# Attention and mixture-of-experts block: three instruction blocks joined into one, and the v projections of four batches made inside the attention of the first

**Profile.** The page is one execution under the profiler, slowest core; times in us unless marked ns, Lnnn a source line. Parts: engine busy times, 40 slices in busy tenths (PEclk is TensorE's granted clock), DMA queues, the critical chain, the costliest instruction groups (busy, mean ns, idle before and its releaser), DMA issues.

```text
span 1290.8 us, 19975 instructions
## 1 busy us (share of the span) xinstructions
PE 1241.1 (96%) x7964; PEld 486.4 (38%) x7964; DVE 470.8 (36%) x1306; ACT 1065.1 (83%) x935; POOL 97.0 (8%) x108
## 2 busy tenths in 40 slices
PE   8779999999999999999999999999999999999997
PEld 5422223223323322323232323232323656666664
DVE  4302003222322332232232314222232687767765
ACT  5579999999999999999999999999998343433332
POOL 1000000000000100000000000000000121111111
PEclk9979999999999999999999999999999999999999
DMA  6505202311402131041123112212111233332430
GB/s 233 188 20 163 70 29 63 102 38 30 136 30 63 54 115 39 29 129 36 38 77 117 38 30 99 67 38 95 41 35 65 79 134 148 115 146 115 147 139 25
DMA packets 48385, 108.25 MB, mean 84 GB/s; under 512 B 7456, under 2 KB 26784, under 8 KB 46240
## 3 DMA queue, kind: packets, MB, share of 16 engines
q1 hardware_dynamic: 47136, 102.72, 24.2%
q10 hardware_dynamic: 1152, 4.19, 1.0%
HBM read 73.08 MB, written 33.82 MB: 83 GB/s over the span
## 4 chain that ended last, share of the span: by engine, by line
PE 53%; ACT 28%; issue 11%; DVE 2%; POOL 0%; POOLq 0%; ACTq 0%; DVEq 0%
ACT p_sb L911 28%; PE psum L837 19%; PE psum L820 11%; PE psum L1049 9%; PE psum L1071 7%; PE psum L1068 2%; PE psum L845 1%; PE psum L558 1%; PE psum L574 1%; DVE act_h L1158 1%; PE psum L1079 0%; DVE o_t L1166 0%; PE psum L551 0%; DVE st L588 0%; PE psum L567 0%
## 5 line engine op out<-in xcount | busy, mean ns | idle before, releaser
L911 ACT ACTIVATE p_sb<-psum 128x1536 f32<-128x1536 f32 (+1 forms) x683 | 919.6, 1617 | 10.7 <-PE psum L820 10.7
L837 PE MATMUL psum<-p_sb,v_w 128*32 128x512 f32 x4096 | 547.2, 606 | 0.1
L820 PE MATMUL psum<-q_sb,k_sb 32*128 32x512 f32 x2048 | 345.2, 497 | 31.5 <-ACT p_sb L911 22.8
L820 PEld LDWEIGHTS psum<-q_sb,k_sb 32*128 32x128 f32 x2048 | 128.9, 182 | 500.4 <-ACT p_sb L911 482.4
L1049 PE MATMUL psum<-parts,w_hi 128*128 128x512 f32 x384 | 178.6, 546 | 0.0
L1133 ACT ACTIVATE act_h<-psum 128x512 f32<-128x512 f32 x128 | 76.4, 597 | 122.0 <-PE psum L1049 120.3
L947 DVE COPY o_sb<-psum 128x512 f32<-128x512 f32 x64 | 44.3, 692 | 360.8 <-PE psum L837 360.8
L1071 PE MATMUL psum<-act_h,e 128*128 128x512 f32 x256 | 130.9, 594 | 1.0 <-DVE act_h L1158 0.8
L837 PEld LDWEIGHTS psum<-p_sb,v_w 128*32 128x32 f32 x4096 | 80.6, 108 | 126.9 <-issue 125.9
L1049 PEld LDWEIGHTS psum<-parts,w_hi 128*128 128x128 f32 x384 | 71.0, 189 | 71.1 <-issue 67.6
L950 DVE RECIPROCAL r_sb<-psum 128x16 f32<-128x16 f32 x64 | 16.5, 258 | 219.3 <-PE psum L845 219.3
(11 more groups left out here) (101 smaller groups left out, 718.7 us busy)
## 6 DMA issues: line engine op xcount, KB each, us to landing
q_sb<-q_rows SPq DMA_DIRECT2D x32, 512.0 KB, 3.6
qk_all<-comb_rows SPq DMA_DIRECT2D x8, 2048.0 KB, 7.3
q_rows<-parts SPq DMA_DIRECT2D x24, 512.0 KB, 5.0
k_rows<-parts SPq DMA_DIRECT2D x24, 512.0 KB, 5.0
k_sb<-k_rows SPq DMA_DIRECT2D x128, 96.0 KB
q_sb<-comb_rows SPq DMA_DIRECT2D x8, 1024.0 KB, 4.4
k_sb<-comb_rows SPq DMA_DIRECT2D x8, 1024.0 KB, 6.6
x_sb<-in_xT ACTq DMA_DIRECT2D x8, 512.0 KB, 5.9
```

Of the source, the lines that this page charges most:

```text
L820: mm = pe.matmul(psum[:, i % (2 * TRIPLE)], k_sb[rows, u, t * P:(t + 1) * P].bitcast(F32R), q_sb[rows, u, c * NC:(c + 1) * NC].bitcast(F32 ...
L837: mm = pe.matmul(psum[32 * j:32 * j + 32, 6 + o % 2], v_w[:, u, t, j, :], p_sb[:, (first_unit + j) % P_RING, :], start=(t == 0), stop=(t = ...
L911: act.activation(p_sb[:, at:at + len(units), :], psum[:, bank:bank + len(units), :], ACT.Exp).then_inc(exps, 1)
```

**Starting point.**

| what | value |
| --- | --- |
| median of 3 runs | 1295.06 us (1290.72 to 1295.45) |
| profiled execution, its own time | 1292.43 us |
| its span in the trace | 1290.8 us |
| TensorE busy | 1241.1 us (96%) |
| ScalarE busy | 1065.1 us (83%) |
| VectorE busy | 470.8 us (36%) |
| ScalarE's exponentials (L911) | 919.6 us in 683 |
| ScalarE busy, 100 to 130 us | 30.00 of 30 us |
| granted TensorE clock, 60 to 70 and 70 to 80 us | 0.72 and 0.59 |
| share of the chain of waits: TensorE, ScalarE, issue | 53%, 28%, 11% |

**Reference program.**

```python
# x: 8 batches x 1024 tokens x 128, f32; 16 heads of 8; 8 experts, the best 2 used
qkv = einsum('bnc,cd->bnd', x, w_qkv)            # q, k, v
attn = softmax(einsum('bhnd,bhmd->bhnm', q * HD ** -0.5, k))
out = einsum('bhnm,bhmd->bhnd', attn, v) -> (b, n, c)
x = layernorm(x + out @ w_proj + b_proj)
shared = (silu(x @ sw1) * (x @ sw3)) @ sw2
comb = gates of the 2 best of sigmoid(x @ router_w.T) (+ bias for the choice), normalized
routed = sum over the 8 experts of comb[:, e] * (gelu(x @ ew1[e]) @ ew2[e])
x = layernorm(x + shared + routed)
```

**Change tried.** The three blocks become one: every engine runs its part of the projection, its branch on `loose` and its part of the attention one after the other. The scores of the first two triples are issued before `loose` is known, and the exponentials wait for `shifts_final`, which GpSimd sets behind its branch. The weights of q, k and of v come in two loads. Batches 1 to 4 have no v in the projection; it is made in eight pieces of 512 tokens, one in each window of batch 0's attention, from x loaded a second time in halves into two buffers, with VectorE in place of ScalarE copying the result out. The fallback is rewritten as a loop.

```diff
-PROJECT_WARM_UP = 5
+PROJECT_WARM_UP = 8
+BOUND_WARM_UP = 2
+LATE_V = (1, 2, 3, 4)
 ...
+        x_half = sb("x_half", [C, NC])
+        x_halves = (turned, x_half)
 ...
+        AHEAD = 2
+        def scores_of(pe, k):
+            for i in units_of(k):
 ...
-            @block.sync
-            def _(sp):
-                sp.dma_start(w_sb[:], w_qkv).then_inc(w_in, 16)
+            def sync_project(sp):
+                sp.dma_start(w_sb[:], w_qkv[:, 0:2 * C]).then_inc(w_in, 16)
+                sp.dma_start(w_v[:], w_qkv[:, 2 * C:3 * C]).then_inc(w_in, 16)
 ...
-                        wait(pe, v_out, count(it, 2, u))
-                        for t in range(NT):
-                            mm = pe.matmul(v_ps[:, t], x_sb[:, u, t * P:(t + 1) * P], w_sb[:, 2 * C:3 * C],
-                                           start=True, stop=True)
-                        mm.then_inc(v_mm, 1)
+                        if it * 2 + u not in LATE_V:
+                            wait(pe, v_out, v_made(it * 2 + u))
+                            for t in range(NT):
+                                mm = pe.matmul(v_ps[:, t], x_sb[:, u, t * P:(t + 1) * P], w_v[:],
+                                               start=True, stop=True)
+                            mm.then_inc(v_mm, 1)
 ...
+                pe.wait_ge(qk_out, 2 * B)
+                for _ in range(BOUND_WARM_UP):
+                    pe.matmul(psum[:, 0], ident[:], qk_all[:, 0, 0, 0:NC], start=True, stop=True)
+                pe.wait_ge(v_out, v_made(B))
+                for k in range(AHEAD):
+                    scores_of(pe, k).then_inc(scores, 1)
                 pe.wait_ge(above_out, 1)
 ...
-                    wait(act, v_mm, count(it, 2, u - 1))
+                    n = it * 2 + u - 2
+                    if n in LATE_V:
+                        act.wait_ge(qk_mm, 2 * n + 2)
+                    elif n >= 0:
+                        act.wait_ge(v_mm, v_made(n + 1))
                     act.dma_start(x_sb[:, u], xT[:, bass.ds((it * 2 + u) * N, N)]).then_inc(x_in[u], 16)
 ...
                         bounds(it, u)
-                        act.wait_ge(v_mm, count(it, 2, u + 1))
+                        if it * 2 + u in LATE_V:
+                            continue
+                        act.wait_ge(v_mm, v_made(it * 2 + u + 1))
 ...
+                pool.wait_ge(loose_out, 1)
                 with pool.If(pool.value_load(loose[:], min_val=0, max_val=HEADS) > 0):
                     rounds(pool, B, body)
                     pool.wait_ge(m_store, GROUPS * 16)
+                    pool.wait_ge(scores_again, 1)
+                pool.memset(neg_half[:], -0.5).then_inc(shifts_final, 1)
 ...
             def sync_attention(sp):
+                def load_half(w):
+                    if w >= 2:
+                        sp.wait_ge(late_mm, w - 1)
+                    at = (LATE_V[0] * CH + w) * NC
+                    sp.dma_start(x_halves[w % 2][:], xT[:, at:at + NC]).then_inc(half_in[w % 2], 16)
                 def body(b, first, last):
+                    if first:
+                        load_half(0)
+                        load_half(1)
 ...
                                     (wp[:], w_proj), (rw[:], router_wT), (s2[:], sw2.rearrange("(s h) c -> h s c", h=P)),
                                     (e2[:], ew2.rearrange("e h c -> h e c")), (pbias[:], b_proj), (rbias[:], router_bias)):
                                 sp.dma_start(dst, src).then_inc(weights_in, 16)
+                        if first:
+                            for w in range(2 + 3 * h, 5 + 3 * h):
+                                load_half(w)
 ...
+                def late_v(w):
+                    pe.wait_ge(half_in[w % 2], 16 * (w // 2 + 1))
+                    pe.wait_ge(o_norm, w)
+                    for t in range(CT):
+                        mm = pe.matmul(psum[:, 6 + (w + 1) % 2, t * P:(t + 1) * P], x_halves[w % 2][:, t * P:(t + 1) * P],
+                                       w_v[:], start=True, stop=True)
+                    mm.then_inc(late_mm, 1)
 ...
-                            if off == turn_off + TRIPLE and not first:
-                                front(b, w)
+                            if off == turn_off + TRIPLE:
+                                if first:
+                                    late_v(w)
+                                else:
+                                    front(b, w)
 ...
             def scalar_attention(act):
+                act.wait_ge(shifts_final, 1)
 ...
+                def take_late_v(w):
+                    n, c = LATE_V[w // CH], w % CH
+                    dst = va[:, n + 1].rearrange("p (g t d) -> p g t d", g=HEADS // GROUP, t=NT)[:, :, c * CT:(c + 1) * CT]
+                    dve.wait_ge(late_mm, w + 1)
+                    dve.tensor_copy(dst, psum[:, 6 + (w + 1) % 2].rearrange("p (t g d) -> p g t d", t=CT, d=GROUP * D)).then_inc(late_out, 1)
 ...
             @block.tensor
             def _(pe):
+                tensor_project(pe)
+                tensor_fallback(pe)
                 tensor_tail(pe, tensor_attention(pe))
```

More of the change, by code:

```diff
@@ L144, in seq_postln_moe_kernel @@
         turned = sb("turned", [C, NC])
+        w_v = sb("w_v", [C, C])
+        x_half = sb("x_half", [C, NC])
+        x_halves = (turned, x_half)
+        half_in = [sem(f"half_in{i}") for i in range(2)]
+        late_mm = sem("late_mm")
+        late_out = sem("late_out")
         u1 = sb("u1", [P, CT, C])
@@ L195, in seq_postln_moe_kernel @@
         v_out = sem("v_out")
+        scores = sem("scores")
+        scores_again = sem("scores_again")
+        shifts_final = sem("shifts_final")
         v_ready = sem("v_ready")
@@ L228, in load_k, with v_made, units_of @@
                              k_rows[bass.ds(g * GROUP + j, 1)].rearrange("h r n -> (h r) n")).then_inc(k_in[u], 16)
+        def v_made(n):
+            return sum(b not in LATE_V for b in range(n))
+        UNITS = ITS * STEPS * GROUP
+        TRIPLES = -(-UNITS // TRIPLE)
+        AHEAD = 2
+        def units_of(k):
+            return range(TRIPLE * k, min(TRIPLE * (k + 1), UNITS))
+        def scores_of(pe, k):
+            for i in units_of(k):
+                s, j = divmod(i, GROUP)
+                it, s = divmod(s, STEPS)
+                (u, c), t = divmod(s // NT, CH), s % NT
+                if j == 0 and c == 0 and t == 0:
+                    pe.wait_ge(q_in[u], 16 * (it + 1))
+                    pe.wait_ge(k_in[u], K_LOADS * (it + 1))
+                rows = slice(ROWS * j, ROWS * (j + 1))
+                mm = pe.matmul(psum[:, i % (2 * TRIPLE)], k_sb[rows, u, t * P:(t + 1) * P].bitcast(F32R),
+                               q_sb[rows, u, c * NC:(c + 1) * NC].bitcast(F32R),
+                               start=True, stop=True)
+            return mm
         def widen_v(pool, it, u):
@@ L235, in seq_postln_moe_kernel @@
         with ExitStack() as ctx:
-            w_sb = sb("w_sb", [C, 3 * C], ctx=ctx)
+            w_sb = sb("w_sb", [C, 2 * C], ctx=ctx)
             x_sb = sb("x_sb", [C, 2, N], ctx=ctx)
-            w_in = sem("w_in", ctx)
-            x_in = [sem(f"x_in{i}", ctx) for i in range(2)]
+            w_in = sem("w_in")
+            x_in = [sem(f"x_in{i}") for i in range(2)]
             k_abs = sb("k_abs", [C, 2], ctx=ctx)
@@ L247, in seq_postln_moe_kernel @@
             above = sb("above", [HEADS, 1], ctx=ctx)
[L248 to L264, removed]
+            k_abs_out = sem("k_abs_out")
+            bound_out = sem("bound_out")
+            bound_mm = sem("bound_mm")
+            bound_max = sem("bound_max")
+            b_step = sem("b_step")
+            above_out = sem("above_out")
+            above_mm = sem("above_mm")
+            loose_out = sem("loose_out")
+            h_one = sem("h_one")
+            h_done = sem("h_done")
+            head_out = sem("head_out")
+            qk_mm = sem("qk_mm")
+            v_mm = sem("v_mm")
+            qk_out = sem("qk_out")
+            id_one = sem("id_one")
+            id_done = sem("id_done")
             qk_ps = psum[:, 0:4, :].rearrange("p (s b) n -> p s (b n)", s=2)
@@ L267, in seq_postln_moe_kernel @@
             b_ps = psum[:, 6:8, :].rearrange("p b n -> p (b n)")
-            block = ctx.enter_context(nc.Block())
-            @block.sync
-            def _(sp):
-                sp.dma_start(w_sb[:], w_qkv).then_inc(w_in, 16)
+            def sync_project(sp):
+                sp.dma_start(w_sb[:], w_qkv[:, 0:2 * C]).then_inc(w_in, 16)
+                sp.dma_start(w_v[:], w_qkv[:, 2 * C:3 * C]).then_inc(w_in, 16)
                 def body(it, first, last):
@@ L290, in _, with tensor_project @@
                 unrolled(B // 2, body)
-            @block.tensor
-            def _(pe):
+            def tensor_project(pe):
                 pe.wait_ge(id_done, 1)
@@ L296, in _ @@
                     pe.matmul(psum[:, 7, 0:P], ident[:], ident[:], start=True, stop=True)
-                pe.wait_ge(w_in, 16)
```

(148 more changed lines are left out.)

**After the run.** Slower: a run takes 0.75% more time than it did.

| | before | after |
| --- | --- | --- |
| median | 1290.72 us (7 runs, 1288.02 to 1295.74) | 1300.58 us (7 runs, 1299.83 to 1302.44) |
| profiled execution | 1292.43 us | 1299.83 us |
| ratio to before (95% interval) | | 1.0075 (1.006 to 1.009) |

The changed kernel is slower by 0.75%. The timeline of the changed kernel answers to the earlier trace rows first: the starts of batches 3 and 5, the bound of batch 3, the number `loose`, GpSimd's memset behind its branch, and the first exponential.

A forecast was written before the change was run, and what follows sets the result against it. ScalarE's exponentials were taken to pace the attention. The handover's -5 us, the projection's 0 and the late third half's +11.5 us summed to +6.5 us on a center of 1294 us: about 1300 us, range 1288 to 1307.

The forecast's parts named there:

- three chances: For the whole kernel's time: faster by over 0.5% 0.14, within 0.5% 0.46, slower 0.40.
- The exponentials move the end: Attention: ScalarE's 683 exponentials, 1.35 us each, 919.6 us, set the pace; whatever delays them moves the end.
- The late half: Attention, window 2: third half lands at 124.21 us, wanted at about 111.5 us; about 11.5 us lost.
- The handover: From `loose` ready to first exponential, 7.2 us before: two block ends dropped, 5 us gained, at most 7.
- The projection: Before attention: dropping four v projections gains 0 us, at most 2, since batch 5 waits for its x.
- The added matmuls: Attention, eight windows: late v's matmuls, 4 x 1.95 = 7.8 us, fit beside the exponentials.

**Why the prediction was right, and which of its terms were off.**

The forecast was 1300 us from a center of 1294 us, slower by 6.5 us; measured were 1300.58 us against 1290.72 us, slower by 9.86 us or 0.75% (0.6 to 0.9%). The direction and the mechanism were right; that the time came within 0.6 us is in part luck, since the center was 3.3 us too high and the forecast loss 3.4 us too small. The largest of the prediction's three chances, 0.46, stood on a change within 0.5%, which did not come. The main cause of the outcome is one load: the third half of x (512 tokens of batch 2, loaded again for the v that the attention makes) stands in SyncE's program behind the stores of batch 1's split k, which is ready only at 101.7 us, and behind the nine weights. It is issued at 112.15 us, 8.05 us after TensorE came to it; TensorE waits 11.86 us for it in program order, and ScalarE, whose exponentials pace the attention, loses 13.69 us of work (12.84 + 0.85). With the third and fourth halves issued ahead of the stores and weights, and everything else kept, the kernel took 1285.46 us, 15.1 us less than the changed kernel and 0.4% less than the kernel before.

- **The exponentials move the end.** This held. Between the two traces they start 7.31 us earlier and take 14.61 us longer from first to last, and the end moves by the sum, 7.30 us. The medians differ by 2.6 us more than this pair of traces; where, no trace shows.
- **The late half.** The prediction said that TensorE would ask for the third half five steps into window 2, stall about 13 us, and cost ScalarE 11.5 us. The mechanism was right. The wait was a little shorter (11.86 us), for the most part since the half landed 3.8 us after its issue, where 4.6 us had been taken from the last weight. The term was still too small, by 2.2 us: ScalarE lost 13.69 us, and the exponentials' stretch grew by 14.61 us. Two of its parts were mis-sized. ScalarE had 1.87 us of work in hand when TensorE stopped (TensorE from 104.10 us, ScalarE out of work at 105.97 us), not 2.7. And TensorE came back at half clock: the granted clock was 0.50 from 110 to 120 us, the late v of that window took 2.08 us, against 1.16 us where the half was early, and ScalarE got its next scores 2.85 us after the half, where the prediction's sum leaves about 1 us. So 11.86 - 1.87 + 2.85 = 12.84 us of idle time, and 0.85 us more at the next triple; 0.9 us of the longer stretch are spread elsewhere. The Trainium skill, page "TensorE: Matmul & The Clock Gate", section "Loop structure matters more than you think", names a long DMA wait between matmuls as what makes TensorE go cold; the trace agrees, with a granted clock of 0.50 behind an 11.86 us wait.
- **The handover.** The prediction took a gain of 5 us, at most 7, for the single block with scores waiting; the time from the branch's number being ready to the first exponential fell from 7.22 to 1.15 us, so 6.07 us were gained. GpSimd's memset, its first work behind the branch in both kernels, divides this: it came 6.20 us after the number before and 1.02 us after it now, so 5.18 us lie between the number and the end of the branching, and the other 0.89 us belong to scores that are no longer made behind it (before, from 69.19 us to the exponential at 70.03 us). All four kernels with one block show 1.15 to 1.16 us. The kernel with the single block, the early scores, the warm-up matmuls and the split load of the weights, but no late v, took 1284.34 us, 0.5% below the kernel before.
- **The projection.** The prediction gave 0 us, at most 2, for dropping four v projections, because batch 5 starts only when its x has landed, and that load waits for a store of bounds. The size held; the wait was another. In the changed kernel the bound of batch 3 waits for no store, and TensorE waits 4.29 us for the x of batch 3, where it had waited 1.18 us: it leaves batch 2 earlier, but batch 3 starts at 25.15 us, hardly before the 25.61 us of the kernel before. In the traced pair the projection ended 1.24 us earlier, but in two other traces that also make no v of batches 1 to 4 there it ended 1.9 to 2.0 us later than before, and in the one with all v back 1.35 us later. It varies by 3.3 us between three traces of the same projection, with batch 5 starting at 38.66 to 41.96 us, always behind its x. Late v bought nothing here that can be measured.
- **The added matmuls.** They were taken to fit beside the exponentials. Nearly so: with the halves early the third window took 14.12 us against 13.61 us without late v, and from the end of the first window to the end of the eighth there were 102.05 us, against 100.55 us without late v and 100.58 us before. So late v cost some 1.5 us over seven windows in these traces. The exponentials' stretch was 926.06 against 923.30 us; the medians differ by 1.1 us, inside the intervals.

What remains open is what the 5.18 us of the handover consist of. Two block ends went and the fallback was rewritten in the same change. In the kernel before, SyncE also read the branch's number last, at 64.0 us, as it waited for the last store of bounds to land; with one block and all v in the projection SyncE read it at 65.5 us, when the first exponential was already running. No run tells these apart.

The loss is a matter of order, with the stores' traffic as a second part. With the third half loaded between the stores and the weights the kernel took 1294.49 us: TensorE waited 6.65 us, since the half was still issued 0.4 us after TensorE came to it, and took 6.2 us to land behind 1.5 MB of stores. With the two halves ahead of the stores TensorE did not wait. The Trainium skill, page "DMA: Bandwidth & Descriptors", section "Rules for kernel authors", says to issue a DMA early and to wait for it late; these runs agree, with 11.86, 6.65 and 0 us of wait as the issue moved from 112 to 108 to 82 us.

**What to carry to other kernels.**

A load that a pacing engine will wait for has to be placed by the program order of the engine that issues it: read in the trace when the issue ahead of it ends, add a landing time, and compare with the moment of use, since every wait and every issue in front of it counts. Look for a DMA wait in a stage before moving work out of it: here the four v projections that left the projection gained nothing that can be measured, as the time went into a wait for x, and they brought their loads and waits into the stage that they moved to. A gain and a loss of similar size can hide in one change, and the start and the length of the pacing engine's work tell them apart.

**What the runs showed of the hardware that was not expected.**

- From the branch's number to GpSimd's first work behind the branch it took 6.20 us with two block ends around the branch, and 1.02 us with the branch in one block, whose fallback was also rewritten.
- Nine weight loads, two of them 512 KB and two only 4 KB, kept SyncE issuing for 7.6 us (104.48 to 112.11 us); small loads were no cheaper to issue, with 0.46 us for the 4 KB of `rw` and 0.48 us for the 512 KB of `x_t`.
- After the wait of 6.65 us TensorE's clock was as low as after that of 11.86 us: it was 0.50 in the 5 us from 115 us on in both, and the late v behind the wait took 2.07 and 2.08 us.
